# A two-stage graph and expert kernel: the second stage in 155 tiles of 128 rows with plain f32 products

**Profiler page.** The page is one execution under the profiler, slowest core; times in us unless marked ns, Lnnn a source line. Parts: engine busy times, 40 slices in busy tenths (PEclk is TensorE's granted clock), DMA queues, the critical chain, the costliest instruction groups (busy, mean ns, idle before and its releaser), DMA issues.

```text
span 620.0 us, 15517 instructions
## 1 busy us (share of the span) xinstructions
PE 506.3 (82%) x3802; PEld 468.7 (76%) x3802; DVE 504.8 (81%) x2102; ACT 332.8 (54%) x804; POOL 333.1 (54%) x375
## 2 busy tenths in 40 slices
PE   1874979788797974104999999999999999999992
PEld 1654768676676863003999999999999999999992
DVE  5699887898988688503999899999989999999892
ACT  4666758576766842002565555555555555555550
POOL 3025133755757576756555555555555555556554
PEclk9989879797988986555999999999999999999997
DMA  8936642434311111656777777778777777777620
GB/s 233 243 100 203 193 132 87 119 107 137 113 32 53 32 53 40 170 161 200 228 208 228 208 218 217 229 223 245 217 227 227 224 236 212 226 210 221 206 87 0
DMA packets 92199, 103.99 MB, mean 168 GB/s; under 512 B 14035, under 2 KB 63469, under 8 KB 92112
## 3 DMA queue, kind: packets, MB, share of 16 engines
q1 hardware_dynamic: 79168, 80.27, 45.7%
q0 software_dynamic: 11216, 21.44, 10.5%
q10 hardware_dynamic: 1728, 1.29, 0.9%
HBM read 79.90 MB, written 26.56 MB: 172 GB/s over the span
## 4 chain that ended last, share of the span: by engine, by line
DVE 54%; issue 15%; PE 13%; ACT 5%; DVEq 4%; POOL 4%; DMA 2%; SPq 2%; POOLq 1%; ACTq 0%
DVE xn L1070 8%; DVE with_low L1078 8%; DVE plus_low L1098 8%; DVE with_both L1083 7%; PE ps_h L1143 5%; DVE xt_lo L1062 4%; ACT xn L556 4%; DVE pre L746 3%; POOL scratch L524 3%; DVE result L1103 2%; DVE st L763 2%; DVEq L1083 2%; PE ps_t L1150 2%; PE ps_t L1133 2%; PE ps_agg L1158 2%
## 5 line engine op out<-in xcount | busy, mean ns | idle before, releaser
L539 POOL DMA_INDIRECT out<-result,out_at x182 | 183.2, 1007 | 138.9 <-DVE result L1103 109.0
L1239 PE MATMUL ps_y<-w_all,gel 128*128 x1456 | 177.0, 275 | 0.0
L1239 PEld LDWEIGHTS ps_y<-w_all,gel 128*128 128x128 f32 x1456 | 170.0, 192 | 0.0
L653 ACT ACTIVATE gel<-ps_hid,w_s 128x256 f32<-128x256 f32 x364 | 143.1, 476 | 31.9 <-PE ps_hid L1230 30.9
L524 POOL DMA_INDIRECT scratch<-pay_early,rows_at x80 | 82.8, 1036 | 110.2 <-DVE pay_early L920 56.5
L646 ACT ACTIVATE xt_hi<-ps_xt 128x256 fp32r<-128x256 f32 x91 | 35.0, 385 | 150.3 <-PE ps_xt L1216 149.2
L1228 PE MATMUL ps_hid<-xt_hi,w_s 128*128 128x256 f32 x364 | 110.3, 303 | 0.0
L1229 PE MATMUL ps_hid<-xt_lo,w_s 128*128 128x256 f32 x364 | 102.7, 282 | 0.0
L1230 PE MATMUL ps_hid<-xt_hi,w_s 128*128 128x256 f32 x364 | 102.5, 282 | 0.0
L1083 DVE SCALAR_TENSOR_TENSOR with_both<-b_rows,pay_c,with_low 128x128 f32<-128x128 f32 x182 | 56.0, 349 | 25.9 <-DVE with_low L1078 25.9
L1070 DVE TENSOR_SCALAR xn<-pay_c 128x128 f32<-128x128 f32 x182 | 54.3, 341 | 27.1 <-DMA pay_c<-scratch 27.1
(11 more groups left out here) (169 smaller groups left out, 717.4 us busy)
## 6 DMA issues: line engine op xcount, KB each, us to landing
w_s<-w_dram SPq DMA_DIRECT2D x182, 257.0 KB
pay_c<-scratch SPq DMA_DIRECT2D x91, 133.0 KB
xs<-in_x SPq DMA_DIRECT2D x32, 256.0 KB, 3.5
adjs<-in_adj SPq DMA_DIRECT2D x32, 256.0 KB, 3.7
out<-result,out_at POOLq DMA_INDIRECT x182
scratch<-zeros POOLq DMA_DIRECT2D x16, 133.0 KB, 3.9
w_dram<-w_block POOLq DMA_DIRECT2D x1, 2056.0 KB, 9.5
scratch<-pay_early,rows_at POOLq DMA_INDIRECT x80
```

The costliest lines, as they stand in the source:

```text
L539: pool.indirect_dma_start(out_rows, bass.IndirectOffsetOnAxis(out_at[:, t % OUT_RING, s:s + 1], 0), result[:, t % OUT_RING, s], None, boun ...
L653: last = nc.scalar.activation(gel[:, t % 2, HC * i + c], ps_hid[:, t % 2, i, c], ACT.Gelu, bias=bias[:, c:c + 1])
L1239: last = nc.tensor.matmul(ps_y[t % 2][:, s, i], gel[:, t % 2, HC * i + c, s * P:s * P + P], w2_all[:, c, bass.ds(e * P, P)], start=c == 0, ...
```

**Old kernel.**

| | before |
|---|---|
| time, median of 3 runs | 622.21 us (618.59 to 622.75) |
| the profiled execution's own time | 621.72 us |
| its span | 620.0 us |
| TensorE busy / weight loads busy | 506.3 us (82%) / 468.7 us (76%) |
| VectorE busy | 504.8 us (81%) |
| ScalarE busy / GpSimd busy | 332.8 us (54%) / 333.1 us (54%) |
| mean granted TensorE clock | 0.911 |

**Reference program.**

```python
def _L0_gnn_ref(x, adj, W_msg, W_upd, bias):
    a = adj.astype(x.dtype)
    h = jnp.einsum('bnf,fu->bnu', x, W_msg)
    msg_sum = jnp.einsum('bij,biu->bju', a, h)
    deg = jnp.sum(a, axis=1)
    messages = jnp.where(deg[..., None] > 0, msg_sum / jnp.maximum(deg, 1.0)[..., None], 0.0)
    out = jnp.einsum('bnf,fu->bnu', x, W_upd) + messages + bias
    return jax.nn.relu(out)
...
    logits = xf @ gate_w + gate_b
    probs = jax.nn.softmax(logits, axis=-1)
    top2_vals, top2_idx = jax.lax.top_k(probs, 2)
    cw = jnp.zeros((N, Ee), dtype=xf.dtype).at[jnp.arange(N)[:, None], top2_idx].add(top2_vals)
...
        h = jax.nn.gelu(xf @ w1 + bb1, approximate=False)
        y = h @ w2 + bb2
        return (acc + we[:, None] * y, None)
...
x = x + _L0_gnn_ref(_layernorm(x, axis=-1), adj, L0_gnn_W_msg, L0_gnn_W_upd, L0_gnn_bias)
x = x + _L0_ffn_ref(_layernorm(x, axis=-1), L0_ffn_gate_w, L0_ffn_gate_b, L0_ffn_W1, L0_ffn_b1, L0_ffn_W2, L0_ffn_b2)
```

**Change tried.** In the second stage a tile has 128 rows instead of 256, there are 155 of them, and the first product is one plain f32 matmul per half of W1. W1 is read from the input as it is: its split into high and low parts, the store of those to DRAM and their load disappear, and b1 stands in a table of its own. ScalarE reads the plan to find its column there. SyncE's plan is packed (two row positions in a word, four pairs in a word), with shifts and masks to unpack. The rings are twice as deep. VectorE's two-step sums are interleaved with other steps.

In the first stage the last eight tiles are routed in four groups of two instead of two groups of four. ScalarE takes the exponentials of the routing together, a slot later or at another place in the slot; VectorE's statistics and refinement steps are reordered. The plan is made for two columns of 128 tiles.

```diff
-SLOTS = 256
-SUB = SLOTS // P
+SLOTS = 128
...
-ROUTE_GROUPS = [1, 1, 2] + 7 * [4]
+ROUTE_GROUPS = [1, 1, 2] + 5 * [4] + 4 * [2]
...
-ROWS_RING = 8
-W1_RING = 4
-OUT_RING = 4
+ROWS_RING = 16
+W1_RING = 8
+OUT_RING = 8
...
+def takes_powers(k):
+
+    share, last = route_share(k), route_share(k - 1)
+    if share and share[1] <= 9 and share[2] > ROUTE:
+        return share[0]
+    if last and last[1] <= 9 < last[2] <= ROUTE:
+        return last[0]
+    return None
...
-            sp.dma_start(w1_raw[:], w1.rearrange("e d h -> d e h")).then_inc(w1_in, 16)
...
-                _, planned[t] = nc.values_load_multi_w_load_instructions(
-                    plan[0:1, t], engines=[mybir.EngineType.SP], min_val=0, max_val=NP * REGION - SLOTS)
+                if t % 2 == 0:
+                    planned["at"] = sp.value_load(pairs_at[0:1, t // 2:t // 2 + 1])
+                if t % 4 == 0:
+                    planned["pair"] = sp.value_load(words[0:1, t // 4:t // 4 + 1])
+                shift = 6 * (t % 4)
+                at = nc.s_assert_within((planned["at"] >> (12 * (t % 2))) & 4095, 0, NP * REGION // SLOTS - 1,
+                                        skip_runtime_bounds_check_because="a pair's region holds all its tiles")
+                planned[t] = at, (planned["pair"] >> (shift + 3)) & 7, (planned["pair"] >> shift) & 7
...
-                wait(sp, gel_ready, 2 * (t - W1_RING + 1))
+                wait(sp, hid_done, 2 * (t - W1_RING + 1))
                 for i in range(2):
-                    sp.dma_start(w1_s[:, t % W1_RING, i].bitcast(F32),
-                                 w1_dram[bass.ds(planned[t][1 + i] & 7, 1)].rearrange("o h c -> (o h) c"))\
+                    sp.dma_start(w1_s[:, t % W1_RING, i], w1[bass.ds(planned[t][1 + i], 1)].rearrange("o d h -> (o d) h"))\
...
-            sp.wait_ge(w1_stored, 16)
-            for t in range(W1_RING):
+            sp.wait_ge(rows_ready, 1)
+            sp.wait_ge(plan_ready, 5)
+            for t in range(W1_RING // 2):
...
-                    if k == 2:
-
-                        pool.wait_ge(w1_hi_ready, 1)
-                        pool.wait_ge(w1_in, 3 * 16)
-                        nc.gpsimd.tensor_tensor(w1_block[:, :, H:2 * H], w1_raw[:], w1_block[:, :, 0:H].bitcast(F32),
-                                                ALU.subtract).then_inc(w1_lo_ready, 1)
-                        pool.wait_ge(w1_lo_ready, 1)
-                        pool.dma_start(w1_dram.rearrange("e h c -> h e c"), w1_block[:].bitcast(F32))\
-                            .then_inc(w1_stored, 16)
...
+                powers_of = takes_powers(k)
                 if inside(k + 2) and k + 2 > 0:
                     keep_xt1(k + 2)
+                if powers_of is not None and not TAKES_LATE[powers_of]:
+                    take_powers(powers_of)
+                    take_second_power(powers_of)
...
-                share = route_share(k)
-                if share and share[1] <= 4 < share[2]:
-                    take_powers(share[0])
-                if share and share[1] <= 9 < share[2]:
-                    take_second_power(share[0])
...
-                if k == 3:
-                    act.wait_ge(w1_in, 3 * 16)
-                    nc.scalar.activation(w1_block[:, :, 0:H], w1_raw[:], ACT.Copy).then_inc(w1_hi_ready, 1)
-
+                if powers_of is not None and TAKES_LATE[powers_of]:
+                    take_powers(powers_of)
+                    take_second_power(powers_of)
...
-            def round_xt(t):
+            def keep_xt(t):
                 act.wait_ge(xt_done, t + 1)
                 wait(act, hid_done, 2 * (t - 1))
-                nc.scalar.activation(xt_hi[:, t % 2], ps_xt[t % 2][:, 0:SLOTS], ACT.Copy).then_inc(xt_hi_ready, 1)
-
-            def gelu(t, i):
+                nc.scalar.activation(xt[:, t % 2], ps_xt[t % 2][:, 0:P], ACT.Copy).then_inc(xt_ready, 1)
+
+            def gelu(t, i, e):
                 act.wait_ge(hid_done, 2 * t + i + 1)
                 wait(act, y_done, t - 1)
-                bias = w1_s[:, t % W1_RING, i, 2 * H:].bitcast(F32)
                 for c in range(HC):
-                    last = nc.scalar.activation(gel[:, t % 2, HC * i + c], ps_hid[:, t % 2, i, c], ACT.Gelu,
-                                                bias=bias[:, c:c + 1])
+                    last = nc.scalar.activation(gel[:, t % 2, HC * i + c], ps_hid[t % 2][i][:, c], ACT.Gelu,
+                                                bias=b1_cols[:, bass.ds(e * HC + c, 1)])
...
                 degrees(k, 1)
-                second_norm(second_dev, 6)
+                first_norm(norm_dev, 6)
                 degrees(k, 2)
-                second_norm(second_dev, 7)
+                first_norm(norm_dev, 7)
                 degrees(k, 3)
-                second_norm(second_dev, 8)
-                row_statistics(ahead, 0)
+                row_statistics(early, 0)
                 if inside(k):
                     mean_messages(k)
-                second_norm(second_dev, 9)
-                row_statistics(ahead, 1)
+                first_norm(norm_dev, 8)
+                row_statistics(early, 1)
                 if inside(k):
                     graph_output(k)
-                first_norm(norm_dev, 6)
-                row_statistics(ahead, 2)
-                first_norm(norm_dev, 7)
-                routes(1)
-                first_norm(norm_dev, 8)
-                row_statistics(ahead, 3)
                 first_norm(norm_dev, 9)
-                routes(1)
+                second_norm(second_dev, 6)
+                row_statistics(early, 2)
                 first_norm(norm_dev, 10)
+                second_norm(second_dev, 7)
+                row_statistics(early, 3)
+                second_norm(second_dev, 8)
+                row_statistics(late, 0)
...
-            def lower_xt(t):
-                dve.wait_ge(xt_hi_ready, t + 1)
-                nc.vector.tensor_tensor(xt_lo[:, t % 2], ps_xt[t % 2][:, 0:SLOTS], xt_hi[:, t % 2].bitcast(F32),
-                                        ALU.subtract).then_inc(xt_ready, 1)
...
+            def add_low_bias(t, a):
                 held = pay_c[:, t % ROWS_RING]
-                wait(dve, both_ready, t)
-                for s in range(SUB):
-                    last = nc.vector.scalar_tensor_tensor(with_low[:, s], b2_rows[:, bass.ds(a * P, P)],
-                                                          held[:, s, W_LOW:W_LOW + 1], held[:, s, 0:P], ALU.mult, ALU.add)
-                last.then_inc(low_ready, 1)
+                wait(dve, both_ready, t - 1)
+                nc.vector.scalar_tensor_tensor(with_low[:, t % 2], b2_rows[:, bass.ds(a * P, P)], held[:, W_LOW:W_LOW + 1],
+                                               held[:, 0:P], ALU.mult, ALU.add).then_inc(low_ready, 1)
+
+            def add_high_bias(t, b):
+                held = pay_c[:, t % ROWS_RING]
                 dve.wait_ge(low_ready, t + 1)
-                for s in range(SUB):
-                    last = nc.vector.scalar_tensor_tensor(with_both[:, t % 2, s], b2_rows[:, bass.ds(b * P, P)],
-                                                          held[:, s, W_HIGH:W_HIGH + 1], with_low[:, s], ALU.mult, ALU.add)
-                last.then_inc(both_ready, 1)
+                wait(dve, plus_ready, t - 1)
+                nc.vector.scalar_tensor_tensor(with_both[:, t % 2], b2_rows[:, bass.ds(b * P, P)],
+                                               held[:, W_HIGH:W_HIGH + 1], with_low[:, t % 2], ALU.mult, ALU.add)\
+                  .then_inc(both_ready, 1)
...
             for t in range(-ROWS_AHEAD, PTILES):
-                if 0 <= t + 2 < PTILES:
-                    lower_xt(t + 2)
-                if 0 <= t + ROWS_AHEAD < PTILES:
-                    normalise_rows(t + ROWS_AHEAD)
-                if 0 <= t + 1 < PTILES:
-                    n = t + 1
+                n = t + 1
+                if 0 <= n < PTILES:
                     if n % 4 == 0:
                         word = dve.value_load(words[0:1, n // 4:n // 4 + 1])
                     shift = 6 * (n % 4)
-                    add_biases(n, (word >> (shift + 3)) & 7, (word >> shift) & 7)
+                    add_low_bias(n, (word >> (shift + 3)) & 7)
+                if 0 <= t + ROWS_AHEAD < PTILES:
+                    normalise_rows(t + ROWS_AHEAD)
+                if 0 <= n < PTILES:
+                    add_high_bias(n, (word >> shift) & 7)
                 if t >= 0:
+                    add_low(t)
                     find_rows(t)
-                    combine(t)
+                    add_high(t)
...
-                    held = w1_s[:, t % W1_RING, i]
                     for c in range(HC):
-                        to = ps_hid[:, t % 2, i, c]
-                        hi, lo = held[:, c * P:c * P + P], held[:, H + c * P:H + c * P + P]
-                        nc.tensor.matmul(to, hi, xt_hi[:, t % 2], start=True, stop=False)
```

(146 more changed lines are left out.)

116 lines of the change are left out of this document (47 added, 69 removed).

**Effect.** Run time went up by 2.1%.

The changed kernel takes 634.75 us (median of 4 runs, 629.82 to 638.56) against 622.0 us before: 1.021 times the time, 95% interval 1.013 to 1.029. It is slower; whether by more than 2%, the interval leaves open.

A forecast was written before the change was run, and what follows sets the result against it. The prediction took TensorE to set the second stage's pace, with SyncE possibly becoming the limit. From 622 us it took 6 for that stage, 10 for the last group, 2 for the start, and added 4: 608 us, range 582 to 634.

The forecast's parts named there:

- SyncE's term: Second stage: SyncE's three transfers take 1.5 us, with the plan 1.9 to 2.2 us per tile; 4 of 10 us lost.
- the way to a slower kernel: Second stage: SyncE needs 2.25 us per tile, the stage takes 349 us, the kernel ends near 643 us.
- TensorE's term: Second stage: a 128-row tile takes TensorE 2.0 us, 155 tiles 310 us instead of 320, so 10 us less.
- VectorE did not become the limit: Second stage: VectorE was forecast close behind TensorE, with some 1.7 us of operations per tile.
- the seam: Between the stages: GpSimd's scatters, 1.28 us apart, end the chain; 8 instead of 16 remain after routing, 10 us less.
- the shorter last group: Between the stages: a last routing group of two tiles leaves only 8 scatters after the routing, 10 us less.
- the shorter start: Start of the second stage: a shorter pipeline gives perhaps 2 us.
- more routing steps: First stage: two more groups put 54 more routing steps on VectorE, 4 us taken back.
- the later exponentials: Routing in the first stage: the later exponentials were counted as nothing.

**Why the prediction was wrong.**

The prediction was 608 us, faster; measured were 634.75 us, slower.

**The main cause.** In the second stage SyncE cannot issue transfers as fast as TensorE uses them up. Every tile of 128 rows needs three issues, as every tile of 256 rows did. One issue holds SyncE for 0.34 us, the register instructions that work out its address take another 0.34 us with their gaps, and the plan is read between tiles: 2.35 us per tile, against 1.90 us that TensorE needs for it when its rows are there. SyncE waited for nobody from 320 to 600 us, while TensorE was busy for 242 of those 280 us. Over 155 tiles the difference is 0.45 x 155 = 70 us, of which some 60 were paid: the first tiles, which SyncE has loaded ahead, still run at TensorE's pace (the chain of waits stays on TensorE until 294 us). With one of the three transfers issued by ScalarE instead, and nothing else changed, the kernel took 574.71 us. With both W1 transfers taken from fixed experts, so without their register work but with all transfers as large and as many, it took 577.06 us (one run). With half the W1 bytes and SyncE's instructions as they were, it took 635.34 us. So it is the issuing, not the moving.

**The step that failed is SyncE's term: "I estimate 1.9 to 2.2 us for it ... and I count 4 us of the 10 as lost".** Meant are SyncE's time per tile and the 10 us that TensorE was to gain over the stage. The prediction named SyncE as the engine that might become the limit, and gave 2.25 us per tile and 643 us as the way to a slower kernel. But it took 1.5 us for the three transfers and guessed the rest, and then priced the term as if SyncE only just missed TensorE's pace: 4 us lost over 155 tiles is 0.03 us per tile. Measured were 2.35 us per tile, 0.45 above TensorE's 1.90. The three transfers with their gaps took 1.69 us (305.31 to 307.00 us), as a W1 issue now starts 0.68 us after the issue before it and not 0.60, and the plan and the address of the next rows took 0.66 us on the mean. The trace of the kernel before had the means to see it: there the issues of rows at 444.53 and 447.83 us stand 3.30 us apart, and when the changed kernel was made to read the plan in the same three-entry way, SyncE needed 3.17 us per tile at the least. SyncE was thus nearly full before, at a pace of 3.52 us per tile. Halving a tile nearly halves TensorE's time but not the number of issues. The packing of the plan saved much (without it the kernel took 783.14 us, one run), and not enough. That the 643 us of the slower way came near the measured 634.75 us is partly luck: SyncE needed 0.10 us per tile more than that way says, and the earlier start of the stage and its quick first tiles gave more than that back.

**TensorE's term was right.** 2.0 us per tile was said; 1.90 us was measured where the rows are there, and 1.91 us on the mean when ScalarE helped to issue. VectorE did not become the limit: in that run, from 320 to 500 us, it was busy for 152.78 of 180 us, or 1.6 us per tile, where 1.7 us was said.

**The first stage and the seam were undervalued.** Counted were 10 us for the shorter last group, 2 us for the shorter start, 4 us back for more routing steps, and nothing for the later exponentials: 8 us in sum. The second stage began 20.5 us earlier. With the routing groups of before the kernel took 643.23 us, so the groups of two are worth 8.5 us net, where 10 less 4 was said; in the traces they lengthen the first loop by 14 us and still end the scatters 6.6 us earlier. That the scatters of finished groups go on meanwhile would explain it, but was not tested. The rest of the change, which the prediction counted as nothing or left out, took 19 us off the first loop. Whether the reordered exponentials and statistics did that, the end of the W1 split on ScalarE and GpSimd, or the granted clock (0.86 to 0.87 from 60 to 160 us before, 0.97 to 1.00 after), was not separated.

**The sum.** Second stage 6 us faster said, 33.2 us longer measured; the part before it 8 us faster said, 20.5 us measured.

**What to carry to other kernels.**

When tiles get smaller, count the instructions of the engine that issues the transfers as you count those of the engine that computes: per tile, with address arithmetic, plan reads and the gaps between them, from the start of one tile's issue to the start of the next. The table of busy times doesn't list an issuer, so one can be full unseen. Where it is, moving a transfer to another engine's queue is the test, and here it was the cure as well.

**What the runs showed of the hardware.**

- Issuing one transfer whose address came from a register held SyncE for 0.33 to 0.35 us, by the medians, whether it moved 64, 66.5, 128, 133 or 257 KB (all to 128 partitions). Single issues of the changed kernel took up to 1.63 us. With W1 at fixed addresses an issue of 128 KB took 0.43 us by the median.
- A register instruction took about 0.04 us and the gap behind it about as much again, so four of them cost as much as the issue. One word of the plan was loaded in about 0.28 us, three with their bound checks and gaps took 1.5 us.
- ScalarE issued one transfer per tile beside its own work of four GELUs and a copy without becoming the limit: such an issue took 0.34 us by the median, and the chain of that run gives ScalarE's queue 0%.
